# Slots of a tile stored row after row, with plain slot numbers, in a two-layer routed kernel

## Chip, core and metric

The kernel runs on one core of a Trainium2 chip. The metric is the device time of one execution in microseconds (us); the kernel before takes 444.33 us, the median of three runs (443.17, 444.33, 444.63).

## What is computed

Two layers over x, 16 sequences of 256 tokens with 128 features, all float32. Each layer normalizes, forms a sequence part `s` and a gate `g`, and adds their product:

```
xn = layernorm(x);  x = x + s(xn) * silu(ffn(xn))
layer 1: s = a decaying complex recurrence along the sequence (per feature)
         ffn = sum over the 4 best of 32 experts of  w * (silu(xn@Wg)*(xn@Wu))@Wd
               + sigmoid(xn@wsh) * shared expert of width 256
layer 2: s = softmax attention within a sequence
         ffn = sum over the 2 best of 8 experts of  w * gelu(xn@Wfc)@Wproj
```

The change concerns the 32 experts of layer 1. Each of the 4096 tokens goes to four of them, so a token's row has to reach four places, and the four results have to come back.

## The kernel before

**Two halves.** The 32 tiles of 128 tokens are treated as two halves of 16 tiles. For a half, VectorE (DVE) ranks every (token, choice) pair inside its expert and gives it a slot. An expert's slots begin at a multiple of 128, so each run of 128 slots, a slot tile, belongs to one expert. A half has 96 slot tiles, handled in 24 groups of four, so there are 48 groups in all.

**Scatter.** GpSimd (POOL) sends the normalized tokens to their slots: for a tile of tokens and a choice, one indirect DMA writes 128 rows of 512 bytes into the DRAM buffer `slot_rows` at the row numbers in `slot_of`. That is 64 scatters in a half (line 556). Before the first it waits for the zero fill of the buffer and for `slots_ready`, which `route` on DVE raises twice in a half: once for two token tiles, once for the other fourteen. Ahead of the scatters in POOL's order stands the clearing of `gate_parts`, a table of layer 2.

**Expert groups.** When all scatters of a half have landed (`sent`), SyncE (SP) loads groups of 256 KB, four ahead, into `rows` (line 459). TensorE (PE) transposes them (L747), multiplies with gate and up weights (L772), transposes the hidden values (L755) and multiplies with the down weights (L763). ScalarE (ACT) copies the result from PSUM (L1061) and issues a 256 KB store to the DRAM buffer `expert_rows` on its own queue (L1063). DVE multiplies in between (L1466). Before the first group of a half, PE transposes two groups and only then starts the products. Before group 0, PE runs five dummy products (`warm`, L591), which wait for the last tile of the shared expert, and so for DVE (L1379), and for a signal that POOL gives four scatters before its last.

**Gather.** When the 24 stores of a half have landed, POOL gathers the expert results, eight indirect DMAs for a sequence (line 570), 64 in a half, and DVE sums them with their weights (L1481). The scatters of both halves and then the gathers of both halves stand on POOL in this order. Layer 2 starts after the sum of sequence 7; its softmax follows on DVE behind that sum.

**Slot to row.** A group is read with one partition holding four rows next to each other (`(g p j) d -> g p (j d)`), so slot s of a half has to lie in row (s >> 9) * 512 + (s & 127) * 4 + ((s >> 7) & 3). `route` works that out on DVE in lines 1334 to 1339 with whole-number operations, each waiting for the one before, twice in a half. It counts each expert's tiles first, and turns tiles into rows by a product with 128 (L1319).

Of the kernel before, what the change touches and what calls it, by code (L numbers as in the profile page):

```python
# [14 lines left out]
ALU = mybir.AluOpType  # L15
# [4 lines left out]
I32 = mybir.dt.int32  # L20
U32 = mybir.dt.uint32

P = 128
# [3 lines left out]
GT = 4  # L27
NG = NT // GT
GW = GT * P
E0, I0, TOP0 = 32, 96, 4  # L30
# [4 lines left out]
HT = NT // NH  # L35
ST = -(-(HT * P * TOP0 + E0 * (P - 1)) // P // GT) * GT
SG = ST // GT
# [13 lines left out]
class Chain:  # L51
# [13 lines left out]
    def link(self, ins):  # L65
        self.after(self.mark(ins))
# [61 lines left out]
def build(nc, x, phazor, phazor_init, last_re, last_im, router_w, w_gate, w_up, w_down, sh_gate, sh_up,  # L128
          sh_down, sh_gate_w, wq, bq, wk, bk, wv, bv, w_gate1, w_fc, w_proj, out):
    slot_rows = [nc.dram_tensor(f"slot_rows{r}", [ST * P, P], F32, kind="Internal").ap() for r in range(NH)]  # L130
    expert_rows = [nc.dram_tensor(f"expert_rows{r}", [ST * P, P], F32, kind="Internal").ap() for r in range(NH)]

    slot_groups = [t.rearrange("(g p j) d -> g p (j d)", p=P, j=GT) for t in slot_rows]
    expert_groups = [t.rearrange("(g p j) d -> g p (j d)", p=P, j=GT) for t in expert_rows]
    x_rows = x.rearrange("b (t p) d -> p (b t) d", p=P)
    out_rows = out.rearrange("b (t p) d -> b p t d", p=P)

# [1 line left out]
    with ctx:  # L139
        def sb(name, shape, dt=F32):  # L140
            return ctx.enter_context(nc.sbuf_tensor(name, shape, dt))
# [72 lines left out]
        tile_end = sb("tile_end", [P, E0])  # L214
        tile_cmp = sb("tile_cmp", [P, E0])
        tile_ex = sb("tile_ex", [P, 1])
        slot_i = sb("slot_i", [P, HT * TOP0], I32)
        slot_a = sb("slot_a", [P, HT * TOP0], I32)

        hs_t = [sb(f"hs_t{u}", [P, 2, SEQ]) for u in range(2)]  # L220
        hs_h = [sb(f"hs_h{u}", [P, 2, SEQ]) for u in range(2)]
# [183 lines left out]
        def _(sp):  # L405
# [50 lines left out]
            def load(r, it, slot):  # L456
                if not (isinstance(it, int) and it < 4 and r == 0):
                    sp.wait_ge(e_xT, r * SG + it - 4 + 1)
                sp.dma_start(rows[slot], slot_groups[r][bass.ds(it, 1), :, :]
                             .rearrange("a p n -> (a p) n")).then_inc(rows_in[slot], 16)  # L460

            for r in range(NH):
                sp.wait_ge(sent[r], 16 * HT * TOP0)
# [18 lines left out]
        def _(pool):  # L482
# [11 lines left out]
                   allow_small_or_imprecise_dtypes=True).then_inc(pool_c, 1)  # L494
            g.iota(iota_t1[:], [[1, SEQ]], base=1, channel_multiplier=0,
                   allow_small_or_imprecise_dtypes=True).then_inc(pool_c, 1)
            g.iota(iota_p[:], [[1, 1]], base=0, channel_multiplier=1,
                   allow_small_or_imprecise_dtypes=True).then_inc(pool_c, 1)
            g.tensor_copy(ident_bf[:], ident[:]).then_inc(pool_c, 1)

# [41 lines left out]
                if n < SEQ:  # L542
                    chain.link(last)
            last.then_inc(tables, 1)
            g.memset(gate_parts[:], 0.0).then_inc(parts_zero, 1)

            for r in range(NH):
                pool.wait_ge(filled[r], 16 * N_FILL)
# [9 lines left out]
                            in_=xn_tok[:, r * HT + t, :], in_offset=None).then_inc(sent[r], 16)  # L558


            for b in range(NSEQ):
                r = b // (NSEQ // NH)
                if b % (NSEQ // NH) == 0:
                    for u in range(4):
                        pool.wait_ge(e_stored[u], 16 * (r + 1) * SG // 4)
                if b >= 4:
                    pool.wait_ge(c_f, b - 3)
                for j in range(2 * TOP0):
                    n = b * 2 * TOP0 + j
                    g.indirect_dma_start(  # L570
                        out=gath[b % 4][:, j, :], out_offset=None, in_=expert_rows[r],
                        in_offset=bass.IndirectOffsetOnAxis(ap=slot_of[:, n:n + 1], axis=0)).then_inc(g_in[b % 4], 16)
# [402 lines left out]
        def _(sc):  # L975
# [80 lines left out]
            def copy_out(n, slot, rnd):  # L1056

                sc.wait_ge(e_dn, n + 1)
                if not (isinstance(rnd, int) and rnd == 0):
                    sc.wait_ge(e_stored[slot], rnd * 16)  # L1060
                a.copy(eo[slot], bank(down_bank(n))).then_inc(e_out, 1)  # L1061
                sc.wait_ge(e_out, n + 1)
                sc.dma_start(expert_groups[n // SG][n % SG:n % SG + 1, :, :].rearrange("a p n -> (a p) n"),  # L1063
                             eo[slot]).then_inc(e_stored[slot], 16)

            for r in range(NH):
                sc.wait_ge(filled[r], 16 * N_FILL)
# [170 lines left out]
        def _(dve):  # L1238
# [43 lines left out]
            def route(r, beside=None):  # L1282
# [28 lines left out]
                beside(4)  # L1311

                link(v.tensor_scalar(cnt_i[:], cum_em[:, :, HT - 1], float(P - 1), None, ALU.add))
                link(v.tensor_scalar(cnt_i[:], cnt_i[:], 7, None, ALU.logical_shift_right))
                link(v.tensor_copy(tiles_e[:], cnt_i[:]))
                link(v.tensor_tensor_scan(tile_end[:], ones[:, 0:E0], tiles_e[:], 0.0, ALU.mult, ALU.add))

                link(v.tensor_tensor(tiles_e[:], tile_end[:], tiles_e[:], ALU.subtract))
                link(v.tensor_scalar(tiles_e[:], tiles_e[:], float(P), None, ALU.mult))  # L1319
                dve.wait_ge(rank_ps, 2 * r + 2)  # L1320
                for c, (a, b) in enumerate(((0, FIRST), (FIRST, HT))):
                    link(v.tensor_tensor(cum_em[:, :, a:b], cum_em[:, :, a:b], tiles_e[:]
                                         .rearrange("p (e a) -> p e a", a=1).to_broadcast([P, E0, b - a]), ALU.add))
                    link(v.tensor_tensor(pos[:, a:b, :], ps[:, 6, a * E0:b * E0].rearrange("p (t e) -> p t e", e=E0),
                                         cum_em[:, :, a:b].rearrange("p e t -> p t e"), ALU.add))
                    for k in range(TOP0):
                        last = v.tensor_tensor(oh4[:, a:b, k, :], pk4[:, a:b, k, :], pos[:, a:b, :], ALU.mult)
                    link(last)
                    beside(5 + 2 * c)
                    of = slice(a * TOP0, b * TOP0)  # L1330
                    link(v.tensor_reduce(top_f[:, of], onehot[:, of, :], AX.X, ALU.add))

                    sl = slot_of[:, (T0 + a) * TOP0:(T0 + b) * TOP0]
                    link(v.tensor_copy(slot_i[:, of], top_f[:, of]))
                    v.tensor_scalar(sl, slot_i[:, of], 9, 9, ALU.logical_shift_right, ALU.logical_shift_left)
                    link(v.tensor_scalar(slot_a[:, of], slot_i[:, of], P - 1, 2, ALU.bitwise_and, ALU.logical_shift_left))
                    link(v.tensor_tensor(sl, sl, slot_a[:, of], ALU.add))
                    link(v.tensor_scalar(slot_a[:, of], slot_i[:, of], 7, GT - 1, ALU.logical_shift_right, ALU.bitwise_and))
                    v.tensor_tensor(sl, sl, slot_a[:, of], ALU.add).then_inc(slots_ready, 1)
                    if c == 0:  # L1340
                        link(v.tensor_scalar(tile_cmp[0:ST, :], tile_end[0:ST, :], iota_p[0:ST, 0:1], None, ALU.is_le))
                        link(v.tensor_reduce(tile_ex[0:ST, :], tile_cmp[0:ST, :], AX.X, ALU.add))
                        v.tensor_scalar(tile_ex[0:ST, :], tile_ex[0:ST, :], float(E0 - 1), None, ALU.min).then_inc(ex_ready, 1)
                        beside(6)
                        dve.wait_ge(tw_exp, r + 1)
                        link(v.tensor_reduce(tsum[:], tw[:], AX.X, ALU.add))
                        link(v.reciprocal(tsum[:], tsum[:]))
                        v.tensor_tensor(top_w[:, T0 * TOP0:(T0 + HT) * TOP0].rearrange("p (t k) -> p t k", k=TOP0), tw[:],
                                        tsum[:].rearrange("p (t a) -> p t a", a=1).to_broadcast([P, HT, TOP0]), ALU.mult)
# [344 lines left out]
```

## Time and profile before

| | before |
|---|---|
| median of three runs | 444.33 us (443.17 to 444.63) |
| the profiled execution | 446.48 us, of which its span 444.7 us |
| busy: PE / PE weight loads | 384.2 us (86%) / 347.4 us |
| busy: DVE / POOL / ACT | 311.8 / 304.1 / 256.5 us |
| indirect DMAs on POOL | 128 scatters, 128.0 us; 128 gathers, 130.5 us |

The span runs from the first to the last instruction. A share of busy time is a mean over stages that have different limits, so the prediction goes by the order of time of the instructions and by what each waited for. A 512 x 512 byte DMA and a 128 x 2048 byte DMA both move 256 KB.

### The profile page before, as it was taken

The page shows a single profiled execution, that of the slowest core. Times are in us where ns is not written, and L with a number is a line of the kernel's source. Part 1 is how long each engine was busy: PE and PEld are TensorE (multiplying, and loading weights), DVE is VectorE, ACT ScalarE, POOL GpSimd, SP SyncE. Part 2 cuts the span into 40 slices and gives each one's busy share as a digit, 9 for nine tenths or more (in the row PEclk, how much of TensorE's full clock was granted, in tenths as well). Part 3 has the DMA queues.
Part 4 walks back from the last instruction along what each step waited for, and adds up shares of the span by engine and source line. Part 5 has one row for each costly group of instructions (what it writes and reads, how often), then busy time and mean ns, then how long its engine had stood idle before and what let it go on. Part 6 is the DMA issues. An engine that isn't in the chain of part 4 may idle for free. (4 is left out here: it accounts for less than half of the span.)

```text
span 444.7 us, 8741 instructions
## 1 busy us (share of the span) xinstructions
PE 384.2 (86%) x2604; PEld 347.4 (78%) x2604; DVE 311.8 (70%) x1113; ACT 256.5 (58%) x504; POOL 304.1 (68%) x364
## 2 busy tenths in 40 slices
PE   2928976995699999997999999897997999779994
PEld 1716965894299999996999998785986988679884
DVE  7987678779147666763746684964589989898453
ACT  2403214421047676762676666457987987789884
POOL 7967777777777777771777777837777777407820
PEclk9975989797789999995999999998999999999999
DMA  8989994111356667536567665331211111101301
GB/s 262 385 214 304 300 405 178 54 49 52 112 176 217 216 217 220 197 123 221 155 209 224 200 197 169 105 115 47 55 49 51 47 53 49 37 1 49 95 13 36
DMA packets 45902, 65.17 MB, mean 147 GB/s; under 512 B 8585, under 2 KB 23330, under 8 KB 45858
## 3 DMA queue, kind: packets, MB, share of 16 engines
q1 hardware_dynamic: 30322, 35.24, 25.4%
q0 software_dynamic: 8192, 16.79, 13.2%
q10 hardware_dynamic: 7344, 12.59, 7.8%
q8 instruction: 23, 0.38, 0.3%
q14 instruction: 21, 0.17, 0.1%
HBM read 28.93 MB, written 35.65 MB: 145 GB/s over the span
## 5 line engine op out<-in xcount | busy, mean ns | idle before, releaser
L556 POOL DMA_INDIRECT slot_rows<-xn_tok,slot_of x128 | 128.0, 1000 | 42.3 <-issue 38.6
L570 POOL DMA_INDIRECT onehot<-expert_rows,slot_of x64 | 64.9, 1014 | 34.5 <-issue 18.9
L570 POOL DMA_INDIRECT route_tmp<-expert_rows,slot_of x64 | 65.6, 1024 | 19.5 <-issue 19.5
L1466 DVE TENSOR_TENSOR act<-sg,ps 128x384 f32<-128x384 f32 x48 | 26.5, 553 | 54.6 <-ACT sg L1052 54.3
L763 PE MATMUL ps<-w_dn,actT 96*128 x384 | 51.2, 277 | 1.3 <-ACT zeros L1061 1.3
L763 PEld LDWEIGHTS ps<-w_dn,actT 96*128 96x128 f32 x384 | 46.8, 192 | 1.7 <-issue 1.7
L1052 ACT ACTIVATE sg<-ps 128x384 f32<-128x384 f32 x48 | 23.5, 490 | 39.8 <-PE ps L772 39.8
L772 PE MATMUL ps<-w_gu,raw_pr 128*128 x192 | 39.0, 350 | 0.2
L772 PE MATMUL ps<-w_gu,raw_fc 128*128 x192 | 37.8, 342 | 0.7 <-ACT raw_fc L1046 0.3
L1061 ACT COPY zeros<-ps 128x512 f32<-128x512 f32 x48 | 28.1, 586 | 14.9 <-PE ps L763 14.6
L772 PEld LDWEIGHTS ps<-w_gu,raw_pr 128*128 128x128 f32 x192 | 34.1, 206 | 0.8 <-issue 0.7
L747 PE MATMUL ps<-ident,rows 128*128 128x128 f32 x192 | 29.9, 280 | 4.6 <-DMA rows<-slot_rows 3.8
L772 PEld LDWEIGHTS ps<-w_gu,raw_fc 128*128 128x128 f32 x192 | 32.5, 199 | 1.7 <-issue 1.7
L755 PE MATMUL ps<-ident,act 128*96 128x128 f32 x192 | 29.5, 277 | 3.2 <-DVE act L1466 3.2
L1627 DVE TENSOR_TENSOR rows<-rows,ps 128x1024 f32<-128x1024 f32 x16 | 19.5, 1217 | 18.1 <-PE ps L924 12.1
L878 PE MATMUL ps<-prT,rows 128*128 128x128 f32 x256 | 31.7, 277 | 0.1
L878 PEld LDWEIGHTS ps<-prT,rows 128*128 128x128 f32 x256 | 30.6, 192 | 0.8 <-issue 0.3
L907 PE MATMUL ps<-xn_tok,fcT 128*128 128x256 f32 x128 | 30.3, 379 | 0.0
L747 PEld LDWEIGHTS ps<-ident,rows 128*128 128x128 f32 x192 | 24.4, 145 | 7.3 <-DMA rows<-slot_rows 6.3
L579 POOL TENSOR_TENSOR w_gu<-w_gu,sh_tok 128x256 f32<-128x256 f32 x14 | 10.2, 730 | 28.5 <-DVE rec L1529 18.9
L1073 ACT COPY actT<-ps 96x512 f32<-96x512 f32 x48 | 28.0, 583 | 2.2 <-PE ps L755 1.2
L1028 ACT ACTIVATE hs_t<-ps 128x512 f32<-128x512 f32 x16 | 9.6, 597 | 34.0 <-PE ps L678 33.9
(244 smaller groups left out, 924.5 us busy)
## 6 DMA issues: line engine op xcount, KB each, us to landing
slot_rows<-zeros SPq DMA_DIRECT2D x12, 1024.0 KB, 12.4
rows<-slot_rows SPq DMA_DIRECT2D x48, 256.0 KB, 2.9
expert_rows<-zeros ACTq DMA_DIRECT2D x48, 256.0 KB, 2.3
x_tok<-in_L_attn_x_dram SPq DMA_DIRECT2D x8, 256.0 KB, 5.9
slot_rows<-xn_tok,slot_of POOLq DMA_INDIRECT x128
out_dram<-w_gu SPq DMA_DIRECT2D x16, 128.0 KB, 1.8
w_dn<-in_L_ffn_w_down_dram SPq DMA_DIRECT2D x1, 1536.0 KB, 16.6
onehot<-expert_rows,slot_of POOLq DMA_INDIRECT x64
```

Of the source, the lines that this page charges most:

```text
L556: g.indirect_dma_start(out=slot_rows[r], out_offset=bass.IndirectOffsetOnAxis(ap=slot_of[:, n:n + 1], axis=0), in_=xn_tok[:, r * HT + t, : ...
L570: g.indirect_dma_start(out=gath[b % 4][:, j, :], out_offset=None, in_=expert_rows[r], in_offset=bass.IndirectOffsetOnAxis(ap=slot_of[:, n: ...
L747: mm = pe.transpose(ps[:, 0, j * P:(j + 1) * P], rows[slot][:, j * P:(j + 1) * P], ident[:])
L755: mm = pe.transpose(ps[0:I0, 5, j * P:(j + 1) * P], act[u][:, j, :], ident[:])
L763: mm = pe.matmul(ps[:, down_bank(n), j * P:(j + 1) * P], actT[u][:, j * P:(j + 1) * P], w_dn[:, bass.ds(e[j] * P, P)], start=True, stop=True)
L772: mm = pe.matmul(ps[:, 1 + 2 * u + j // 2, (j % 2) * 256:(j % 2) * 256 + 2 * I0], exT[u][:, j * P:(j + 1) * P], w_gu[:, bass.ds(e[j], 1), ...
L878: mm = pe.matmul(ps[:, 3, j * P:(j + 1) * P], hg[u][:, c, j * P:(j + 1) * P], prT[:, c, :], start=(c == 0), stop=(c == CH1 - 1))
L907: mm = pe.matmul(ps[:, 4 + c // 2, (c % 2) * SEQ:(c % 2 + 1) * SEQ], fcT[:, c, :], turned_rows(b), start=True, stop=True)
L1052: a.activation(sg[u][:].rearrange("p (a b) i -> p a b i", a=2), ps[:, 1 + 2 * u:3 + 2 * u, :].rearrange("p a (b i) -> p a b i", b=2)[:, :, ...
L1061: a.copy(eo[slot], bank(down_bank(n))).then_inc(e_out, 1)
L1073: a.copy(actT[u][:], ps[0:I0, 5, :]).then_inc(e_aTs, 1)
L1466: v.tensor_tensor(act[u][:].rearrange("p (a b) i -> p a b i", a=2), sg[u][:].rearrange("p (a b) i -> p a b i", a=2), ps[:, 1 + 2 * u:3 + 2 ...
```

## The change

Rows of a group now lie in slot order. Partition p of a group takes rows p, 128 + p, 256 + p and 384 + p of it: four runs of 512 bytes in place of one of 2048, in the loads on SP's queue and in the stores on ACT's queue. The slot number is then the row number, and one cast writes it. Tiles are counted in rows from the start: a mask rounds an expert's count to a multiple of 128 where a shift divided it, the product with 128 is gone, and the comparison that finds each tile's expert uses multiples of 128. The clearing of `gate_parts` moves behind the scatters. The number of DMAs and their sizes stay.

```
-    slot_groups = [t.rearrange("(g p j) d -> g p (j d)", p=P, j=GT) for t in slot_rows]
-    expert_groups = [t.rearrange("(g p j) d -> g p (j d)", p=P, j=GT) for t in expert_rows]
+    slot_groups = [t.rearrange("(g j p) d -> g p j d", p=P, j=GT) for t in slot_rows]
+    expert_groups = [t.rearrange("(g j p) d -> g p j d", p=P, j=GT) for t in expert_rows]
...
-                sp.dma_start(rows[slot], slot_groups[r][bass.ds(it, 1), :, :]
-                             .rearrange("a p n -> (a p) n")).then_inc(rows_in[slot], 16)
+                sp.dma_start(rows[slot].rearrange("p (j d) -> p j d", j=GT), slot_groups[r][bass.ds(it, 1), :, :, :]
+                             .rearrange("a p j d -> (a p) j d")).then_inc(rows_in[slot], 16)
...
-            g.iota(iota_p[:], [[1, 1]], base=0, channel_multiplier=1,
+            g.iota(iota_p[:], [[1, 1]], base=0, channel_multiplier=P,
...
-            g.memset(gate_parts[:], 0.0).then_inc(parts_zero, 1)
...
+            g.memset(gate_parts[:], 0.0).then_inc(parts_zero, 1)
             for b in range(NSEQ):
...
-                sc.dma_start(expert_groups[n // SG][n % SG:n % SG + 1, :, :].rearrange("a p n -> (a p) n"),
-                             eo[slot]).then_inc(e_stored[slot], 16)
+                sc.dma_start(expert_groups[n // SG][n % SG:n % SG + 1, :, :, :].rearrange("a p j d -> (a p) j d"),
+                             eo[slot].rearrange("p (j d) -> p j d", j=GT)).then_inc(e_stored[slot], 16)
...
-                link(v.tensor_scalar(cnt_i[:], cnt_i[:], 7, None, ALU.logical_shift_right))
+                link(v.tensor_scalar(cnt_i[:], cnt_i[:], (1 << 24) - P, None, ALU.bitwise_and))
...
-                link(v.tensor_scalar(tiles_e[:], tiles_e[:], float(P), None, ALU.mult))
...
-                    link(v.tensor_copy(slot_i[:, of], top_f[:, of]))
-                    v.tensor_scalar(sl, slot_i[:, of], 9, 9, ALU.logical_shift_right, ALU.logical_shift_left)
-                    link(v.tensor_scalar(slot_a[:, of], slot_i[:, of], P - 1, 2, ALU.bitwise_and, ALU.logical_shift_left))
-                    link(v.tensor_tensor(sl, sl, slot_a[:, of], ALU.add))
-                    link(v.tensor_scalar(slot_a[:, of], slot_i[:, of], 7, GT - 1, ALU.logical_shift_right, ALU.bitwise_and))
-                    v.tensor_tensor(sl, sl, slot_a[:, of], ALU.add).then_inc(slots_ready, 1)
+                    v.tensor_copy(sl, top_f[:, of]).then_inc(slots_ready, 1)
```

On DVE, in `route` for the first half, from the tile counts to the first slot numbers, before (`tile_end` holds each expert's end, `top_f` the slot numbers as floats, `slot_i` and `slot_a` are scratch):

```order
L1316 SCALAR_TENSOR_TENSOR tile_end<-ones,tiles_e 128x32
L1318 TENSOR_TENSOR tiles_e<-tile_end,tiles_e 128x32
L1319 TENSOR_SCALAR tiles_e<-tiles_e 128x32
L1322 TENSOR_TENSOR route_tmp<-route_tmp,tiles_e 128x32x2
L1324 TENSOR_TENSOR route_tmp<-ps,route_tmp 128x64
L1327 TENSOR_TENSOR onehot<-picked,route_tmp 128x2x32 x4
L1331 TENSOR_REDUCE top_f<-onehot 128x8
L1334 CAST slot_i<-top_f 128x8
L1335 TENSOR_SCALAR slot_of<-slot_i 128x8
L1336 TENSOR_SCALAR slot_a<-slot_i 128x8
L1337 ISA slot_of<-slot_of,slot_a 128x16
L1338 TENSOR_SCALAR slot_a<-slot_i 128x8
L1339 ISA slot_of<-slot_of,slot_a 128x16
```

The same place now, where line numbers are two to eight lower:

```order
L1314 SCALAR_TENSOR_TENSOR tile_end<-ones,tiles_e 128x32
L1316 TENSOR_TENSOR tiles_e<-tile_end,tiles_e 128x32
L1319 TENSOR_TENSOR route_tmp<-route_tmp,tiles_e 128x32x2
L1321 TENSOR_TENSOR route_tmp<-ps,route_tmp 128x64
L1324 TENSOR_TENSOR onehot<-picked,route_tmp 128x2x32 x4
L1328 TENSOR_REDUCE top_f<-onehot 128x8
L1331 CAST slot_of<-top_f 128x8
```

Six instructions are gone ahead of the signal: the product and five behind the cast. The five stand a second time for the other fourteen tiles, and all of it a second time for the second half.

On POOL, from the end of the recurrence's tables (`trig`) to the first gathers, before:

```order
L519 TENSOR_TENSOR trig<-trig,tab_tmp 128x128
L520 TENSOR_TENSOR trig<-trig,tab_tmp 128x128
L545 MEMSET gate_parts 128x1024
L556 DMA slot_rows<-xn_tok,slot_of 12288x128 x60
L555 MEMSET cs 128x1
L556 DMA slot_rows<-xn_tok,slot_of 12288x128 x68
L570 DMA onehot<-expert_rows,slot_of 128x128 x16
```

And now:

```order
L517 TENSOR_TENSOR trig<-trig,tab_tmp 128x128
L518 TENSOR_TENSOR trig<-trig,tab_tmp 128x128
L553 DMA slot_rows<-xn_tok,slot_of 12288x128 x60
L552 MEMSET cs 128x1
L553 DMA slot_rows<-xn_tok,slot_of 12288x128 x68
L558 MEMSET gate_parts 128x1024
L568 DMA onehot<-expert_rows,slot_of 128x128 x16
```

The clearing has moved past all 128 scatters and stands ahead of the first gather.

## Rows read from the trace of the kernel before

**Rows 1.** Timeline of POOL: start us, us, instruction [idle before <-releaser].

```profile
28.12 0.95 POOL L545 MEMSET gate_parts<- 128x1024 bf16 x1
32.81 1.25 POOL L556 DMA_INDIRECT slot_rows<-xn_tok,slot_of  x1 [3.73 <-DVE slot_of L1339]
...
115.86 0.97 POOL L556 DMA_INDIRECT slot_rows<-xn_tok,slot_of  x1 [0.30 <-issue]
...
198.59 0.97 POOL L556 DMA_INDIRECT slot_rows<-xn_tok,slot_of  x1 [0.30 <-issue]
209.34 0.99 POOL L570 DMA_INDIRECT onehot<-expert_rows,slot_of  x1 [9.78 <-DMA expert_rows<-zeros]
```

**Rows 2.** Timeline of DVE, the sum of sequence 7.

```profile
296.28 0.61 DVE L1481 SCALAR_TENSOR_TENSOR trig<-route_tmp,top_w,sh_tok 128x128 f32<-128x128 f32 x2 [2.51 <-DMA route_tmp<-expert_rows,slot_of]
```

**Rows 3.** Timeline of DVE, route of the first half.

```profile
27.89 1.21 DVE L1319 TENSOR_SCALAR tiles_e<-tiles_e 128x32 f32<-128x32 f32 x1
29.14 0.23 DVE L1322 TENSOR_TENSOR route_tmp<-route_tmp,tiles_e 128x64 f32<-128x64 f32 x1
...
30.81 0.17 DVE L1334 CAST slot_i<-top_f 128x8 int32<-128x8 f32 x1
...
31.70 0.17 DVE L1339 CUSTOM_DVE_ANT_0 slot_of<-slot_of,slot_a 128x16 uint16<-128x16 uint16 x1
```

**Rows 4.** Timeline of DVE, route of the second half.

```profile
97.89 0.18 DVE L1319 TENSOR_SCALAR tiles_e<-tiles_e 128x32 f32<-128x32 f32 x1
...
111.40 0.34 DVE L1335 TENSOR_SCALAR slot_of<-slot_i 128x56 int32<-128x56 int32 x1
...
112.44 0.24 DVE L1351 CAST tile_expert<-ps 1x96 int32<-1x96 f32 x1
112.61 0.40 DVE L1379 TENSOR_TENSOR sh_tok<-ps,sh_gate_t 128x256 f32<-128x256 f32 x1
```

**Rows 5.** Timeline of PE, start of the expert groups.

```profile
113.07 6.36 PE L591 MATMUL ps<-zeros,ident 128*128 128x512 f32 x10 [2.06 <-DVE sh_tok L1379]
120.80 0.66 PE L747 MATMUL ps<-ident,rows 128*128 128x128 f32 x4 [1.38 <-DMA rows<-slot_rows]
...
123.00 2.43 PE L772 MATMUL ps<-w_gu,raw_fc 128*128 x8
...
135.20 1.47 PE L772 MATMUL ps<-w_gu,raw_fc 128*128 x8
```

**Rows 6.** Timeline of SP, the first four loads of groups.

```profile
118.11 1.80 SPq L459 DMA_DIRECT2D rows<-slot_rows  x4
```

**Rows 7.** Timeline of PE, the second group of the second half.

```profile
206.37 1.11 PE L747 MATMUL ps<-ident,rows 128*128 128x128 f32 x4 [0.88 <-DMA rows<-slot_rows]
```

**Rows 8.** Timeline of ACT, a step of the first half and its last store.

```profile
133.41 0.49 ACT L1052 ACTIVATE sg<-ps 128x384 f32<-128x384 f32 x1 [0.72 <-PE ps L772]
...
203.51 0.33 ACTq L1063 DMA_DIRECT2D expert_rows<-zeros  x1
```

**Rows 9.** Loads of x: issue ns min/median/max, first and last; then time to landing.

```profile
L410 SPq DMA_DIRECT2D x_tok<-in_L_attn_x_dram x8: 415/1057/2647, 1.3 to 20.5; - x8
...
DMA to landing us min/median/max: 3.6/5.9/12.5
```

**Rows 10.** Loads of groups, time to landing.

```profile
DMA to landing us min/median/max: 2.6/2.9/5.3
```

**Rows 11.** Stores of groups: issue ns, and time to landing.

```profile
L1063 ACTq DMA_DIRECT2D expert_rows<-zeros x48: 326/326/336, 132.7 to 297.6; - x48
...
DMA to landing us min/median/max: 2.0/2.3/3.2
```

**Rows 12.** DMA from 5 to 6 us (loads of x), then from 8 to 16 us (fill).

```profile
DMA packets 699, 0.34 MB, mean 343 GB/s; under 512 B 29, under 2 KB 699, under 8 KB 699
...
DMA packets 1639, 3.26 MB, mean 407 GB/s; under 512 B 48, under 2 KB 48, under 8 KB 1639
```

**Rows 13.** Busy us (instructions) of PE, PEld, DVE, ACT, POOL; PEclk, DMA share, GB/s.

```profile
123.60:126.90 3.30, 3.30 (x12) 3.30 (x12) 0.55 (x1) 0.49 (x1) 2.69 (x3) 0.50 0.63 201
```

More of the change, by code:

```diff
@@ L216, in build @@
         tile_ex = sb("tile_ex", [P, 1])
-        slot_i = sb("slot_i", [P, HT * TOP0], I32)
-        slot_a = sb("slot_a", [P, HT * TOP0], I32)
         hs_t = [sb(f"hs_t{u}", [P, 2, SEQ]) for u in range(2)]
```

## The prediction

> **What bounds the kernel now.** I read the page first: PE is busy for 86% of the span, but POOL issues 256 indirect DMAs of about 1 us. So I read the order of time on POOL next, then on DVE ahead of POOL, then on PE behind it, and last the DMA view for the size of runs.
>
> POOL has two waits in 260 us that are not its own. It is free at 29.07 us, when the clearing of `gate_parts` ends, and waits 3.73 us for the slot numbers; it then sends 64 scatters up to 116.83 and 64 more up to 199.56 without a stop, and waits 9.78 us for the last store of the first half before the gathers start at 209.34 [rows 1]. What the reader is to see: the brackets of the first scatter and of the first gather name somebody else, the others say "issue". At the far end DVE waits 2.51 us for the gathers of sequence 7 at 296.28 [rows 2], and the softmax of layer 2 stands behind that sum on DVE. So one chain runs from the slot numbers of the first half over POOL's scatters, the first half of the expert groups and POOL's gathers into layer 2, and from there PE, ACT and DVE carry a shift of their start to the end.
>
> PE belongs to the same chain twice. It starts the first group at 120.80 after waiting for the loaded rows [rows 5], which SP asks for at 118.11, when the scatters have landed [rows 6]. It starts the second half in the same way: the transposes of its second group waited for rows until 206.37 [rows 7].
>
> **Term 1: the slot numbers, 2.14 us earlier.** The product with 128 goes: the next instruction stood at 29.14 and can stand at 27.89, which is 1.25 us [rows 3]. Its twin in the second half took 0.18 us [rows 4], so about 1.03 of these 1.21 us are a stall. It ends together with the clearing on POOL (27.89 + 1.21 = 29.10; 28.12 + 0.95 = 29.07) [rows 1, 3], and the clearing leaves this place too. The cast now gives the final number, so `slots_ready` comes at 30.81 + 0.17 = 30.98 in place of 31.70 + 0.17 = 31.87, which is 0.89 us [rows 3]. The sum is 2.14. POOL, free when its table work ends at about 28.1, then waits some 2.5 us, still for DVE, and starts at 32.81 - 2.14 = 30.67. The scatters keep their number, sizes and pace, so both halves land 2.14 us earlier: the first loads of groups are issued at 115.97, not 118.11. The mask costs what the shift cost, and the multiples of 128 cost nothing; both are one instruction for one.
>
> The stall deserves a second look. The rows show one instruction stretched to the end of a POOL instruction. The Trainium skill, page "SBUF — State Buffer", section "Who interferes with whom", says that DVE and GpSimd share one pair of ports as an exclusive lock, and that an addition of two tensors in SBUF is held only by a GpSimd instruction that reads SBUF. By that, the next DVE instruction could be held only by the table work that ends about when the clearing starts, 28.12 - 27.89 = 0.23 us; without any such lock the stall could come again in full, which is the second rival below. The sum takes 0.
>
> **Term 2: PE's dummy products have to be earlier too.** They run from 113.07 for 6.36 us, to 119.43, and start after DVE's last L1379 [rows 5]. With rows at about 119 they would be in the way if they stayed. They don't: ahead of L1379 the second half of `route` loses the product (about 0.2), the first block of five (0.89 as above) and the second block (112.44 - 111.40 = 1.04), and DVE goes from there into L1379 without a pause [rows 3, 4]. That is 2.1 us, so they end at 117.3. POOL's signal moves by 2.14 as well.
>
> **Term 3: narrower runs, where a load is waited for.** 256 KB in 512-byte runs at 343 GB/s take 0.76 us, in wide runs at 407 GB/s 0.64 [rows 12]; that is the lower end, 0.12 us. The loads of x have just the new shape, and the fastest landed after 3.6 us [rows 9], the fastest load of a group after 2.6 [rows 10]; that is the upper end, 1.0 us. It is an upper end because the x loads are the first of the program. I take 0.4 for a load that PE waits for, nearer to the rate. The first group then starts at 120.80 - 2.14 + 0.4, 1.74 us earlier. The other loads are asked for four groups ahead. From the step at 133.41 to the last store at 203.51 there are some 20 groups [rows 8], about 3.5 us each, so a load has over 10 us for its 2.9 [rows 10]; 0.4 more is hidden. If that cover went, each of the 46 groups would cost it.
>
> The Trainium skill, page "DMA: Bandwidth & Descriptors", section "Specifications", gives 512 bytes as the smallest transfer at line rate. By it this term and the next would be 0, and the end 2.1 us earlier, the first rival. The trace does not agree: 343 against 407 GB/s [rows 12].
>
> **Term 4: the last store of the first half.** It is issued at 203.51 [rows 8], now 1.74 earlier, and POOL goes on at 209.34, 5.8 us later [rows 1], where a store usually lands after 2.3 [rows 11]: it shares the queues with the four loads that start the second half. Five times 256 KB take 3.22 us at the one rate and 3.82 at the other, 0.6 more. Bounds: a gain of 0.4, since the loads come 2.14 earlier and the store only 1.74, so that more of them is out of its way; and a loss of 1.5, the five landing one after the other with a third of a microsecond more each. I take 0.6. The gathers start at 209.34 - 1.74 + 0.6 = 208.2, which is 1.1 us earlier (between 0.2 and 2.1 earlier). PE starts the second half about 1.7 earlier, so it is not what holds layer 2 back.
>
> **Terms of nothing.** The clearing costs POOL 0.95 us after its last scatter, inside a wait of 9.78 [rows 1]; without that wait it would delay the gathers by 0.95. The stores' issue on ACT, 0.326 us [rows 11], may become the 0.415 of the quickest x load [rows 9]; ACT idles 0.72 us ahead of L1052 in a step [rows 8], which takes it. Block and product in the first half's other fourteen tiles: their numbers are needed by the ninth scatter, long after.
>
> **Sum.** The gathers are issued one by one at POOL's pace, and sequence 7 was waited for [rows 2], so its sum and layer 2 come 1.1 us earlier, and the end with them. The profiled execution took 446.48 us with a span of 444.7; it would take 445.4. It lies 2.15 above the median of the runs; with the same shift the median goes from 444.33 to 443.2.
>
> **Rivals.** Less than 1.33 us (0.3%) from 444.33 counts as no change throughout, about what a measurement of this kernel can tell.
>
> First, the narrow runs cost nothing where it matters: the full 2.14 arrives, 442.2. For it: in the second half's start, loads and store lie behind a landing time that is far above what their bytes take. Against it: the two rates.
>
> Second, the stall stays and only changes its instruction, so term 1 is 1.11: 1.11 - 0.4 - 0.6 leaves 0.1, so 444.2. The same comes out when the loads take their upper end at both places. For it: POOL's table work still runs up to the clearing's old start. Against it: the clearing is gone from there.
>
> Third, slower: ACT is held by the issue of its stores. The x loads' issue took 1.06 us in the median and 2.65 at most, against 0.326 for a store [rows 9, 11]. With 0.72 us of idle time ahead of L1052, it decides from an issue of about 1.05 us on; at 1.2 it would be 0.15 in each of 48 groups, 7 us, so 451. Against it: the long issues stood behind the megabyte fills, and a store has over 3 us before the next.
>
> Fourth, slower too: PE's clock. From 123.6 to 126.9 the granted clock was 0.50, the lower of the two levels (1.2 of 2.4 GHz) [rows 13], after PE had waited between the dummy products and the rows, and eight products of L772 took 2.43 us in place of 1.47 [rows 5]. The wait of 1.38 grows to 119.06 - 117.3 = 1.8. If that keeps PE at the lower level for three more groups at about 1 us each, 1.1 earlier becomes 1.9 later: 446.2. Against it: the drop is there already.
>
> **How the numbers follow.** Forecast 46%, with its own range from 0.4 to 1.8 us earlier, 442.5 to 443.9; about two fifths of that lie beyond 1.33. First rival 20%, second 22%, third 4%, fourth 8%. Faster: 0.18 + 0.20 = 0.38. Same: 0.28 + 0.22 = 0.50. Slower: 0.12. The range for 8 in 10 runs from 441.4, the first rival less what three runs of before differ from their median, to 445.2, the second rival and an execution 1 us above it; the slower ends are left out.
>
> **What would show it.** Right: first scatter near 30.7 with a wait of about 2.5 us for DVE; first transposes of rows near 119.1; first gather near 208.2; the sum of sequence 7 still waiting for its gathers. Landing of loads near 3.3 and of stores near 2.5 us. Wrong: an instruction of DVE near 28 us that is stretched again; a load or store whose landing grows by more than 1 us; an issue on ACT above 0.7 us; a later start of the gathers than 209.34; more stretches at 0.50 of the clock than before.

## The result, and the profile after

The changed kernel takes 442.20 us, the median of 20 runs (439.64 to 446.29); the kernel before, run beside it, took 443.88 us (441.55 to 446.60). The ratio is 0.9959, with a 95% interval from 0.9939 to 0.9979, so 1.8 us less, between 0.9 and 2.7. The ratio leaves out one slow run, that of 446.29 us. Its profiled execution took 441.94 us with a span of 440.2.

Three more comparisons of the same two kernels, made with the experiments below, gave 0.9942 [0.9919, 0.9965], 0.9938 [0.9919, 0.9958] and 0.9964 [0.9946, 0.9983]. The mean of the four ratios is 0.9951, which of 444 us is 2.2 us. The forecast was 1.1 us with a range of its own from 0.4 to 1.8. The first comparison alone holds both the forecast and the first rival, in which the whole 2.14 us arrive. The four together give 1.7 to 2.6 us (an estimate from their intervals), which holds the rival and leaves out the 1.1.

The timeline of POOL after answers to [rows 1] (start us, us, instruction [idle before <-releaser]):

```profile
27.49 0.41 POOL L518 TENSOR_TENSOR trig<-trig,tab_tmp 128x128 f32<-128x128 f32 x1
30.52 1.25 POOL L553 DMA_INDIRECT slot_rows<-xn_tok,slot_of  x1 [2.63 <-DVE slot_of L1331]
...
196.34 0.97 POOL L553 DMA_INDIRECT slot_rows<-xn_tok,slot_of  x1 [0.30 <-issue]
197.31 0.97 POOL L558 MEMSET gate_parts<- 128x1024 bf16 x1
206.56 1.00 POOL L568 DMA_INDIRECT onehot<-expert_rows,slot_of  x1 [8.28 <-DMA expert_rows<-zeros]
```

The first scatter starts 2.29 us earlier, and its bracket still names DVE. The last scatter is 2.25 us earlier, the first gather 2.78. The clearing stands between scatter and gather, and the wait behind it names the stores.

The timeline of DVE after, route of the first half and then the end of that of the second, answers to [rows 3, 4]:

```profile
27.28 0.29 DVE L1316 TENSOR_TENSOR tiles_e<-tile_end,tiles_e 128x32 f32<-128x32 f32 x1
27.60 0.37 DVE L1319 TENSOR_TENSOR route_tmp<-route_tmp,tiles_e 128x64 f32<-128x64 f32 x1
...
29.42 0.17 DVE L1331 CAST slot_of<-top_f 128x8 int32<-128x8 f32 x1
...
107.28 0.19 DVE L1331 CAST slot_of<-top_f 128x56 int32<-128x56 f32 x1
107.39 0.24 DVE L1343 CAST tile_expert<-ps 1x96 int32<-1x96 f32 x1
107.56 0.40 DVE L1371 TENSOR_TENSOR sh_tok<-ps,sh_gate_t 128x256 f32<-128x256 f32 x1
```

Where the product stood at 27.89, the addition stands at 27.60, and takes 0.37 in place of 0.23. Of these 0.29 us, 0.28 were there ahead of the first changed instruction: the scan in front of it (L1309 before, L1307 after) started at 25.30 before and at 25.02 after, and in all 13 profiles of this case it starts somewhere between 24.79 and 25.39. The slot numbers are final at 29.59 instead of 31.87: 2.28, which is 2.14 + 0.28 - 0.14. So 2.0 of it belong to the change.

PE, SP and ACT after, the places of [rows 5 to 8], and DVE at the sum of sequence 7 as in [rows 2]:

```profile
109.39 7.03 PE L589 MATMUL ps<-zeros,ident 128*128 128x512 f32 x10 [2.27 <-POOL cs L552]
118.49 0.66 PE L745 MATMUL ps<-ident,rows 128*128 128x128 f32 x4 [2.07 <-DMA rows<-slot_rows]
...
120.78 2.50 PE L770 MATMUL ps<-w_gu,raw_fc 128*128 x8 [0.16 <-issue]
...
126.53 1.56 PE L770 MATMUL ps<-w_gu,raw_fc 128*128 x8 [0.32 <-ACT raw_fc L1044]
...
202.44 1.12 PE L745 MATMUL ps<-ident,rows 128*128 128x128 f32 x4 [1.68 <-DMA rows<-slot_rows]
...
115.50 2.10 SPq L457 DMA_DIRECT2D rows<-slot_rows  x4
...
201.42 0.37 ACTq L1061 DMA_DIRECT2D expert_rows<-zeros  x1
...
292.09 0.61 DVE L1473 SCALAR_TENSOR_TENSOR trig<-route_tmp,top_w,sh_tok 128x128 f32<-128x128 f32 x2 [2.73 <-DMA route_tmp<-expert_rows,slot_of]
```

Read it as a row of shifts along one chain: loads asked for 2.61 us earlier, first transposes 2.31 earlier, last store 2.09, first gather 2.78, sum of sequence 7 4.19, end of the span 4.5. The last figures are larger than the 2.2 us of the timed runs because one execution of either kernel stands for itself: that of before lies 2.6 us above the median of the runs beside it, that of after 0.3 below its own. So the shifts up to the first half are read from the profiles, and what arrives at the end from the ratios.

One more place matters, which neither the rows ahead of the prediction nor the prediction read: how layer 2 begins on ACT. ACT first computes `out_cs` from the sums of sequences 6 and 7. Then it loads the table for its first activation of layer 2, whose input is a product of PE (L907 before, L905 after) that stands on PE behind the second half of the expert groups. ACT before:

```profile
298.50 0.63 ACT L1078 ACTIVATE out_cs<-trig 128x512 f32<-128x512 f32 x1 [0.95 <-DVE trig L1481]
299.67 1.28 ACT L1150 ACT_TABLE_LOAD   x1 [0.54 <-PE ps L907]
```

and after:

```profile
294.31 0.63 ACT L1076 ACTIVATE out_cs<-trig 128x512 f32<-128x512 f32 x1 [0.75 <-DVE trig L1473]
295.65 1.28 ACT L1148 ACT_TABLE_LOAD   x1 [0.70 <-PE ps L905]
```

In both, the table load still waits for PE, 0.54 and 0.70 us, when the step that needs the sum is done. So PE's second half ends last there, and the gathers have about half a microsecond of room. It is so in ten of the 13 profiles, with waits from 0.39 to 1.08 us. In plain_again, plain_fourth and later20 the load follows `out_cs` at once, and that had waited 2.3 to 2.6 us for DVE's sum. From this load to the end of the span it is 143.1 to 146.2 us in all 13.

PE's second half begins 2.07 us earlier (first products at 207.28 and 205.21), the table load 4.02. The rest goes with that execution of before: PE waited 0.93 us for DVE at 276.88, behind a sum that had waited 5.09 for its gathers, and from 288 to 292 us the granted clock was 0.65 (1.00 after), so that eight products of L772 took 2.90 us where eight of L770 take 1.56 after.

The rows on loads (first two) and stores (last two), which answer to [rows 10, 11], with issue ns min/median/max:

```profile
L457 SPq DMA_DIRECT2D rows<-slot_rows x48: 372/373/677, 115.5 to 266.6; - x48
DMA to landing us min/median/max: 2.8/3.1/4.6
L1061 ACTq DMA_DIRECT2D expert_rows<-zeros x48: 366/366/423, 130.5 to 293.6; - x48
DMA to landing us min/median/max: 2.3/2.4/4.3
```

A load lands 0.2 us later in the median than before, a store 0.1, and the issue on ACT rose from 326 to 366 ns. The two queues show the price of the narrow runs as a sum (part 3 of the page: packets, MB, share of 16 engines' span), before:

```profile
q1 hardware_dynamic: 30322, 35.24, 25.4%
...
q10 hardware_dynamic: 7344, 12.59, 7.8%
```

and after:

```profile
q1 hardware_dynamic: 48754, 35.24, 26.4%
...
q10 hardware_dynamic: 25776, 12.59, 10.1%
```

The stores' queue (q10) moves the same 12.59 MB in 3.5 times as many packets, which take 30% more of the engines' time. It is a real price. The experiments ask whether it gets to the end.

### The profile page after: what moved, and what is told of

Read it like the earlier page. It is cut to its first block and busy times, and to the rows that moved or that the text cites. A ratio compares the mean times of both kernels' runs of the same rounds, so it can differ in the third digit from the quotient of the medians.

```text
span 440.2 us, 8719 instructions
## 1 busy us (share of the span) xinstructions
PE 378.6 (86%) x2604; PEld 344.2 (78%) x2604; DVE 307.1 (70%) x1091; ACT 256.6 (58%) x504; POOL 301.4 (68%) x364
## 3 DMA queue, kind: packets, MB, share of 16 engines
q10 hardware_dynamic: 25776, 12.59, 10.1%
## 5 line engine op out<-in xcount | busy, mean ns | idle before, releaser
L568 POOL DMA_INDIRECT route_tmp<-expert_rows,slot_of x64 | 63.4, 991 | 19.5 <-issue 19.5
L770 PE MATMUL ps<-w_gu,raw_fc 128*128 x192 | 37.9, 343 | 0.7 <-ACT raw_fc L1044 0.3
L770 PE MATMUL ps<-w_gu,raw_pr 128*128 x192 | 37.5, 340 | 0.4 <-issue 0.2
L770 PEld LDWEIGHTS ps<-w_gu,raw_fc 128*128 128x128 f32 x192 | 32.6, 200 | 1.8 <-issue 1.8
L770 PEld LDWEIGHTS ps<-w_gu,raw_pr 128*128 128x128 f32 x192 | 32.9, 201 | 1.0 <-issue 0.9
L876 PE MATMUL ps<-prT,rows 128*128 128x128 f32 x256 | 33.1, 285 | 0.1
L876 PEld LDWEIGHTS ps<-prT,rows 128*128 128x128 f32 x256 | 32.0, 199 | 0.8 <-issue 0.3
L905 PE MATMUL ps<-xn_tok,fcT 128*128 128x256 f32 x128 | 30.3, 380 | 0.0
```

Of the source, the lines that this page charges most:

```text
L568: g.indirect_dma_start(out=gath[b % 4][:, j, :], out_offset=None, in_=expert_rows[r], in_offset=bass.IndirectOffsetOnAxis(ap=slot_of[:, n: ...
L770: mm = pe.matmul(ps[:, 1 + 2 * u + j // 2, (j % 2) * 256:(j % 2) * 256 + 2 * I0], exT[u][:, j * P:(j + 1) * P], w_gu[:, bass.ds(e[j], 1), ...
L876: mm = pe.matmul(ps[:, 3, j * P:(j + 1) * P], hg[u][:, c, j * P:(j + 1) * P], prT[:, c, :], start=(c == 0), stop=(c == CH1 - 1))
L905: mm = pe.matmul(ps[:, 4 + c // 2, (c % 2) * SEQ:(c % 2 + 1) * SEQ], fcT[:, c, :], turned_rows(b), start=True, stop=True)
```

## Experiments

Theory: the time follows the start of the first scatter one to one, and the layout of the rows costs nothing at the end. Rivals: the narrow runs cost about 1 us, as terms 3 and 4 said; the narrow runs themselves bring the gain; the start of the gathers alone holds layer 2.

All were timed in five rounds beside before, in three sets, each on one chip. Before took 445.06 us in the set of plain_again, plain_wide, chain_narrow and clear_late, 443.66 in that of later20, clear_early, two_loads and plain_third, and 443.31 in the last.

| run | median us | ratio to before [95%] | first scatter | first gather |
|---|---|---|---|---|
| plain_again | 442.04 | 0.9942 [0.9919, 0.9965] | 30.21 | 206.44 |
| plain_wide | 442.06 | 0.9931 [0.9909, 0.9952] | 30.30 | 205.64 |
| chain_narrow | 443.46 | 0.9971 [0.9949, 0.9993] | 32.52 | 207.41 |
| clear_late | 443.18 | 0.9951 [0.9927, 0.9975] | 31.43 | 207.00 |
| later20 | 445.64 | 1.0055 [1.0034, 1.0077] | 35.02 | 211.28 |
| clear_early | 441.74 | 0.9967 [0.9944, 0.9990] | 30.56 | 205.21 |
| two_loads | 441.28 | 0.9950 [0.9929, 0.9971] | 30.23 | 203.66 |
| plain_third | 440.74 | 0.9938 [0.9919, 0.9958] | 30.64 | 204.77 |
| narrow_second | 443.99 | 1.0007 [0.9984, 1.0030] | 32.55 | 208.02 |
| wide_second | 441.89 | 0.9958 [0.9937, 0.9979] | 30.87 | 206.10 |
| plain_fourth | 441.66 | 0.9964 [0.9946, 0.9983] | 30.49 | 207.39 |

The two right columns (us) are from the one profiled execution of each; before has 32.81 and 209.34 there.

**plain_again, plain_third, plain_fourth.** The changed kernel without an edit, so that each set has it.

> The changed kernel once more, as the measure for the runs beside it. Chain theory (the end follows the first scatter, and 512-byte runs cost nothing where it shows): 1.5 to 2.2 us below the kernel before, first scatter 2.1 to 2.4 us earlier. Runs theory (the narrow runs take back 0.4 at each awaited load and 0.6 at the last store, as forecast): about 1.1 below.

> The changed kernel as it is, the measure for the three beside it: 1.5 to 2.5 us below the kernel before.

> The changed kernel beside the other two on one chip. Chain theory: 0.995 (2.1 us), below narrow_second by 0.4 to 0.5% and equal to wide_second. If the gain came from the narrow runs: equal to narrow_second and below wide_second.

All three lie near 0.995. In the last set it is equal to wide_second and below narrow_second, as the chain theory wanted.

**plain_wide and wide_second.** The changed kernel with the wide runs of before:

```
-    slot_groups = [t.rearrange("(g j p) d -> g p j d", p=P, j=GT) for t in slot_rows]
-    expert_groups = [t.rearrange("(g j p) d -> g p j d", p=P, j=GT) for t in expert_rows]
+    slot_groups = [t.rearrange("(g p j) d -> g p (j d)", p=P, j=GT) for t in slot_rows]
+    expert_groups = [t.rearrange("(g p j) d -> g p (j d)", p=P, j=GT) for t in expert_rows]
```

with the load and the store as they were.

> The changed kernel with runs of 2048 bytes again, slot numbers still plain, so that rows meet other experts' weights than they should; the work and its order are the same. Chain theory: within 0.3 us of the changed kernel, landing of loads and stores back at 2.9 and 2.3 us in the median. Runs theory: 0.6 to 1.1 us faster than the changed kernel, and the first gather earlier by that much against the first scatter.

> The new chain with the old wide runs (rows meet other experts' weights, the amount of work is the same), a second time beside the changed kernel. If narrow runs cost nothing, its ratio is that of the changed kernel within 0.2%, near 0.995. If they cost 1.0 us as terms 3 and 4 said, it is 0.2% lower than that of the changed kernel.

The queue's cost is back at the old level in wide_second (part 3 of its page):

```profile
q1 hardware_dynamic: 30322, 35.24, 25.9%
...
q10 hardware_dynamic: 7344, 12.59, 7.8%
```

A load lands after 2.8 us in the median. The time, however, does not fall. Taking both sets together, the 23 runs of the changed kernel beside the 18 runs of this one, the narrow runs cost 0.03 us, give or take 0.75 (difference of the means, two standard errors). The 1.0 us of terms 3 and 4 is outside of that; half a microsecond would not be.

**chain_narrow and narrow_second.** The changed kernel's layout, with the old work ahead of the slot numbers put back: an idle product in the place of L1319 (by 1.0), five operations behind the cast, and the clearing in its old place.

```
+                link(v.tensor_scalar(tiles_e[:], tiles_e[:], 1.0, None, ALU.mult))
...
-                    v.tensor_copy(sl, top_f[:, of]).then_inc(slots_ready, 1)
+                    link(v.tensor_copy(sl, top_f[:, of]))
+                    v.tensor_scalar(slot_i[:, of], sl, 9, 9, ALU.logical_shift_right, ALU.logical_shift_left)
...
+                    v.tensor_tensor(slot_i[:, of], slot_i[:, of], slot_a[:, of], ALU.add).then_inc(slots_ready, 1)
```

> The changed kernel's runs of 512 bytes, with the six DVE instructions put back as work on scratch ahead of the signal and the clearing back ahead of the scatters. Chain theory: within 0.5 us of the kernel before, first scatter where it stood there, near 32.8. Runs theory: 0.6 to 1.1 us slower than the kernel before. A third theory, that narrow runs help (scatters and loads in one order of memory): 0.5 to 1.5 us faster than before without any help of the chain.

> The kernel with narrow runs, but with the old chain of the numbers and the clearing in its old place, a second time, because the first look left it 1.3 us faster than before though its first scatter came only 0.3 us earlier. If the chain alone carries the time and narrow runs cost nothing, the ratio is 0.998 to 1.001. If narrow runs themselves gain time, it is again near 0.997 and the interval leaves out 1. If narrow runs cost what terms 3 and 4 said (1.0 us), it is 1.001 to 1.003.

The first came out too fast for a kernel whose first scatter is only 0.3 us earlier, and could have meant that the narrow runs gain something; it was tried a second time for that. The second is at 1.0007. The mean of the two, 0.9989, is 0.5 us below before with an uncertainty of some 0.7 (an estimate from the two intervals), so a gain by the narrow runs is not shown. Against these 24 runs the changed kernel of the same two sets is faster by 1.55 us, give or take 0.77; the 2.14 of term 1 lie in it, the 1.1 of the whole forecast as well. The stall is back to the hundredth, DVE and POOL of chain_narrow:

```profile
27.62 1.21 DVE L1319 TENSOR_SCALAR tiles_e<-tiles_e 128x32 f32<-128x32 f32 x1
...
27.84 0.95 POOL L545 MEMSET gate_parts<- 128x1024 bf16 x1
32.52 1.25 POOL L556 DMA_INDIRECT slot_rows<-xn_tok,slot_of  x1 [3.73 <-DVE slot_i L1339]
```

**clear_late.** The kernel before with the clearing alone moved.

```
-            g.memset(gate_parts[:], 0.0).then_inc(parts_zero, 1)
...
+            g.memset(gate_parts[:], 0.0).then_inc(parts_zero, 1)
             for b in range(NSEQ):
```

> The kernel before with one edit, the clearing of gate_parts moved behind the scatters. Chain theory with the stall on POOL's clearing: the product with 128 takes 0.2 us in place of 1.21, the first scatter comes 1.0 us earlier, the end 0.8 to 1.0. Rival (the stall has another cause, and stays): the product still takes over 1 us, no change.

DVE and POOL of clear_late:

```profile
27.27 0.32 DVE L1319 TENSOR_SCALAR tiles_e<-tiles_e 128x32 f32<-128x32 f32 x1
...
31.43 1.25 POOL L555 DMA_INDIRECT slot_rows<-xn_tok,slot_of  x1 [3.52 <-DVE slot_of L1339]
```

The same product on the same data takes 0.32 us in place of 1.21 when POOL does not clear beside it. That is 0.89 of the 1.03 that term 1 called a stall. The kernel is faster by 2.2 us (1.1 to 3.3), with a first scatter that is 1.38 earlier; more than was expected. Of the 1.38, about 0.6 is an earlier start of the product (27.27 against 27.89), ahead of where the clearing stood, and the addition behind it takes 0.38 in place of 0.23, so the edit itself is worth some 0.7 at this place. Against plain_again of the same set it is 0.68 us slower, give or take 1.34, where the first scatters are 1.22 apart. So it shows a gain, but not its size.

**clear_early.** The changed kernel with the clearing back in its old place, ahead of the scatters; the product stays out.

```
+            g.memset(gate_parts[:], 0.0).then_inc(parts_zero, 1)
...
-            g.memset(gate_parts[:], 0.0).then_inc(parts_zero, 1)
             for b in range(NSEQ):
```

> The changed kernel with the clearing of gate_parts back ahead of the scatters. Chain theory: without the product with 128 no DVE instruction there is held by the clearing, the slot numbers come last as before, so the first scatter stays near 30.5 and the end within 0.4 us of the changed kernel. Rival (the stall moves to the next DVE instruction): the first scatter 1 us later, the end 0.8 to 1.0 us later.

DVE and POOL of clear_early:

```profile
27.11 0.49 DVE L1316 TENSOR_TENSOR tiles_e<-tile_end,tiles_e 128x32 f32<-128x32 f32 x1
27.64 0.37 DVE L1319 TENSOR_TENSOR route_tmp<-route_tmp,tiles_e 128x64 f32<-128x64 f32 x1
...
27.87 0.95 POOL L543 MEMSET gate_parts<- 128x1024 bf16 x1
30.56 1.25 POOL L554 DMA_INDIRECT slot_rows<-xn_tok,slot_of  x1 [1.74 <-DVE slot_of L1331]
```

Here the addition starts 0.23 us ahead of the clearing, as the product did (27.89 and 28.12 in before), and it does not stretch to the clearing's end: 0.37, as without it. The first scatter stands at 30.56 against 30.52. So the part of the change that moves the clearing does nothing for the scatters once the product is gone. The time is 1.1 us, give or take 1.05, above that of plain_third; whether that is real stays open, since nothing in the profile answers to it and the intervals of the two ratios overlap.

**later20.** The changed kernel with 20 idle products by 1.0 in a row ahead of the cast of the first two tiles.

```
+                    if r == 0 and c == 0:
+                        for _ in range(LATER):
+                            link(v.tensor_scalar(top_f[:, of], top_f[:, of], 1.0, None, ALU.mult))
```

> The changed kernel with 20 more multiplications by 1 on DVE, each waiting for the one before, ahead of the first slot numbers of the first half. Some 0.2 us each by the rows of that place: the first scatter 4.1 us later, near 34.5. Chain theory: every later start follows in full and the end comes 3.7 to 4.3 us later than in the changed kernel. Rival (the start has slack behind it, and the change gained mostly elsewhere): 0 to 2 us later.

DVE and POOL of later20:

```profile
29.79 4.09 DVE L1334 TENSOR_SCALAR top_f<-top_f 128x8 f32<-128x8 f32 x20
...
35.02 1.25 POOL L554 DMA_INDIRECT slot_rows<-xn_tok,slot_of  x1 [6.77 <-DVE slot_of L1335]
```

The first scatter is 4.38 us later than in plain_third, and the median 4.90 us (the means 5.06, give or take 1.07). A delay of DVE 410 us ahead of the end comes out in full: nothing between takes it up.

**two_loads.** The changed kernel, in which the third load of the second half waits until the first half's last store has landed, so that the store shares the queues with two loads and not four.

```
                     ...
+                    if r and it == 2:
+                        sp.wait_ge(e_stored[3], 16 * SG // 4)
```

> The changed kernel; SP issues only two loads of the second half at first and the other two when the last store of the first half has landed. Chain theory (the last store is late because it shares the queues with four loads, and the gathers hold layer 2): that store lands 2 to 3 us after its issue in place of 5, the first gather comes 2 us earlier against the store, the end 0.8 to 2 us below the changed kernel. Rival (layer 2 is held by PE's second half as well): gathers earlier, end within 0.4 us.

ACT, POOL and SP of two_loads:

```profile
200.54 0.37 ACTq L1063 DMA_DIRECT2D expert_rows<-zeros  x1
...
292.67 1.28 ACT L1150 ACT_TABLE_LOAD   x1 [0.60 <-PE ps L907]
...
203.66 1.00 POOL L570 DMA_INDIRECT onehot<-expert_rows,slot_of  x1 [7.41 <-DMA expert_rows<-zeros]
...
196.59 8.78 SPq L457 DMA_DIRECT2D rows<-slot_rows  x5
```

The first gather comes 3.1 us after the issue of the store, against 5.1 to 7.0 in the four profiles of the changed kernel. So the loads do hold up that store. But the time is not less: 0.75 us, give or take 1.04, above plain_third. About two microseconds saved at the place of term 4 bring at most 0.3. Two reasons are possible: that layer 2 waits for PE's second half as much as for the gathers, or that the two delayed loads, which PE needs soon after, take back what the store gains. The trace speaks for the first. The table load waits 0.60 us for PE's L907 here too, while PE waits for no rows anywhere in the second half. This execution is the quickest of its twelve (439.21 us), and PE's second half is earlier in it as well, so it can't show what the gathers alone would do.

## Why the prediction was right or wrong

**The chain: right from its head to the end, not in its path.** The start of the first scatter was said to pass through the first half, the gathers and layer 2 to the end. That it arrives, later20 shows with a delay (4.38 in, 4.90 out) and clear_late with a gain. That it passes through the gathers alone isn't so: in ten of 13 profiles layer 2 starts when PE's second half has ended, which hangs on the same row of scatters (term 4).

**Term 1: right, with its two parts.** 2.14 was said and 2.28 came, of which 0.28 is an earlier start and -0.14 the longer addition. The wait on POOL was to be about 2.5 and was 2.63. The second rival, a stall that only changes its instruction, is out: the addition took 0.37 us both with the clearing beside it (clear_early) and without. The rule of the Trainium skill, page "SBUF — State Buffer", section "Who interferes with whom", that such an addition isn't held by a GpSimd instruction that reads nothing in SBUF, agrees with that row. The 0.14 us that the addition takes more stand beside POOL's last instruction of the tables (27.49 to 27.90 after) and not beside the clearing, since it takes 0.38 in clear_late too; that the tables are the cause was not tried. What the prediction left out is that the move of the clearing is idle beside the loss of the product: either of the two edits ends the stall.

**Term 2: right in what it was for, not in its size.** The dummy products start at 109.39, 3.68 us earlier rather than 2.1, and wait for POOL's signal now, not for DVE, whose L1371 came 5.05 earlier. They end at 116.42, ahead of the rows at 118.49.

**Term 3: too large.** From SP's request to the first transposes it is 2.99, 2.81, 2.88 and 2.87 us in the four profiles of the changed kernel, 2.69, 2.87, 2.74 and 2.69 in four with wide runs (before, clear_late, plain_wide, wide_second). The means are 2.89 and 2.75: 0.14 where 0.4 was said, close to the lower end of 0.12. The landing of loads went from 2.9 to 3.1; 3.3 was said.

**Term 4: the step that failed.** The prediction put "I take 0.6. The gathers start at 209.34 - 1.74 + 0.6 = 208.2", and the sum of sequence 7 and layer 2 were to move with them; of the other path it said "PE starts the second half about 1.7 earlier, so it is not what holds layer 2 back". That last step failed. In the kernel before already, the table load on ACT waited 0.54 us for PE when the sum's part was done. By the prediction's own shifts the sum's part would have been done at 298.50 + 0.63 - 1.1 = 298.0 and PE's at 299.67 - 1.74 = 297.9, so that about 1.6 us would have arrived and not 1.1: most of the 0.6 fell into room that was there.

The size of the 0.6 stays open. The gathers started at 206.56, and the time from the store's issue to the first gather was 5.14, not 5.83 + 0.6 = 6.4. One execution doesn't settle it, since this time differs between executions of the same kernel: 5.14, 5.63, 5.38 and 7.03 in the four of the changed kernel, 5.83, 5.24, 4.19 and 5.65 in four with wide runs. Their means are 5.8 and 5.2, so a loss of about the size said may be there, within this spread. What the timed runs show is that terms 3 and 4 together are 0.03 ± 0.75 us at the end, in place of 1.0, and two_loads that time saved at this place isn't given back at the end. The two rates were also of different transfers, loads of x and stores of zeros [rows 12], and a rate seen in the queues was taken for a time on the path. The Trainium skill, page "DMA: Bandwidth & Descriptors", section "Specifications", with its 512 bytes for line rate would have had the end right; the queue's share, up from 7.8 to 10.1% for the same bytes, still speaks against it as a statement on the rate.

**The sum, with what came.** 2.14 less 0.14 for the longer addition and 0.14 of term 3 is 1.9 us, inside the 1.7 to 2.6 of the four comparisons.

**Terms of nothing: right.** The clearing lies inside the wait for the stores (0.97 of it, with 8.28 left). ACT's issue rose to 366 ns, far below the 1.05 us from which the third rival decides.

**The fourth rival: did not come.** The wait ahead of the rows grew from 1.38 to 2.07 us, more than said, and the clock dropped to the lower of the two levels as before and for as long [rows 13]. Busy us (instructions) of PE, PEld, DVE, ACT and POOL, then PEclk, DMA share and GB/s:

```profile
121.30:124.60 3.30, 3.30 (x12) 3.30 (x11) 0.56 (x1) 0.49 (x1) 2.48 (x3) 0.50 0.59 185
```

The eight products of the next group took 1.56 us again.

**The weights.** The first rival got 20% because its evidence, a store whose landing is far above what its bytes take, was set against two rates. What would have told forecast and rival apart was in the trace of the kernel before, in a row that the prediction didn't read: what ACT's table load waited for.

## What to carry to other kernels

Where one chain sets the end, a microsecond of dependent small operations at its head is worth a microsecond at the end, here over 410 us; count these operations first. The price of narrower DMA runs is paid in the queues' time, and it is a term only where the transfer is waited for and the path behind it has no second holder: ask what else ends there at about the same time before it is added, and read it from the bracket of the first instruction that needs both. Where two edits remove one stall, try each alone, for one of them may be idle.

## What the runs showed of the hardware beside this

An indirect DMA that POOL issues took 0.95 to 1.00 us almost everywhere [rows 1], but some took about twice as long. In the cases read, DVE was busy at that time with operations that take two inputs from SBUF. POOL and then DVE of before:

```profile
74.15 0.97 POOL L556 DMA_INDIRECT slot_rows<-xn_tok,slot_of  x1 [0.31 <-issue]
75.43 1.95 POOL L556 DMA_INDIRECT slot_rows<-xn_tok,slot_of  x1 [0.30 <-issue]
...
75.37 1.22 DVE L1403 TENSOR_TENSOR_SCAN rec<-decay,rec 128x512 f32<-128x512 f32 x1
```

and of after:

```profile
264.39 2.23 POOL L568 DMA_INDIRECT onehot<-expert_rows,slot_of  x1 [0.30 <-issue]
...
263.61 0.60 DVE L1473 SCALAR_TENSOR_TENSOR trig<-onehot,top_w,sh_tok 128x128 f32<-128x128 f32 x2
264.13 1.66 DVE L1473 SCALAR_TENSOR_TENSOR trig<-onehot,top_w,trig 128x128 f32<-128x128 f32 x6
```

Which of the gathers meet such work changes with every shift. From its first to its last, the first half's 64 gathers took 84.37 us in before and 82.83 in after, and that accounts for the extra 1.4 us between the first gather (2.78) and the sum of sequence 7 (4.19) in these two executions. That the meeting is the cause was seen side by side and not tried.
